# Attention inside a fused Mamba, attention and experts kernel: k copied once a group, placed by four transfers, and a group's front moved two slots ahead

## The chip, the core and the metric

The kernel runs on one core of one Trainium2 chip, as one program. The metric is the device time of one execution in microseconds (us). The core has five engines that run side by side, each its own list of instructions in order: TensorE (PE; its weight loads are shown as PEld), VectorE (DVE), ScalarE (ACT), GpSimd (POOL) and SyncE (SP, which here issues most of the DMA transfers). They wait for each other through semaphores.

## What is computed

A layer of selective state space (Mamba) and a layer of attention with experts, each added to its input, over 8 x 1024 rows of 128 numbers. The attention runs over the first axis of its input: each block of 8 rows that the kernel's masks separate, with 4 heads of 32 numbers. Cut to what matters:

```python
x = x + layernorm(mamba(layernorm(x)))          # 8192 rows x 128, f32
qkv = x @ Wqkv.T + bqkv                         # q, k, v: 128 numbers a row, 4 heads of 32
scores = einsum('bhqd,bhkd->bhqk', q, k) / sqrt(32)
o = einsum('bhqk,bhkd->bhqd', softmax(scores), v)
y = layernorm(x' + o @ Wo.T + bo) * g1 + be1    # x' is layernorm(x)
idx = argmax(y @ Wg.T)                          # one of 8 experts a row
z = layernorm(y + relu(y @ W1[idx] + b1[idx]) @ W2[idx] + b2[idx]) * g2 + be2
out = x + z
```

## The kernel before

**Stages.** The Mamba layer takes the first 823 us of the span, in 16 steps, and leaves its rows in device memory (`x_rows`). The change leaves that stage alone; of the attention, the fronts of groups 0 and 1 are done in its last steps, and those keep their order too. Then the attention runs over 16 groups of 512 rows (4 tiles of 128), numbered j = 0 to 15, and after it the experts over 72 tiles of rows sorted by expert. Experts begin 65 slots after the attention, so that the last groups' attention and the first tiles overlap.

**Slots.** The order of the work is a table by slots, written out by hand. Each engine has a function `slot(s)` and is given slots s = -9, -8, ... in turn; `due(s, q)` names the group whose stage q falls into slot s, that is j = (s - q) / 4, and `later(s, q, made)` the same for groups from `made` on. So one group begins every 4 slots, and a stage's number is its distance in slots from its group's scores (stage 0). There is no clock in it: an engine goes through its slots as fast as its waits allow, and within a slot in the order of the lines.

**A group's front** is what has to be done ahead of its scores, and the engines on which it stands, with its slot before: the rows' load from `x_rows` by SP (`load_x`, -13); their mean and variance by DVE (`b_stats`, -11); the reciprocal root by ACT (`b_root`, -10); the shift by DVE (`b_shift`, -9); the normalised rows by POOL (`norm_part`, -6); their transpose by PE and its copy by ACT (`turn_x` -5, `copy_xT` -4); q and k by PE (`project_qk`, -4); their copies with the bias by ACT (`copy_q`, `copy_k`, -3); v by PE, its copy by ACT, its part of the gate's logits by DVE (`project_v` -2, `copy_v` and `logits_of_x` -1); v's store to device memory by SP (`store_v`, 0) and its load into a block-diagonal layout (`load_v`, 1). `with_bias` (POOL, -3) makes the rows that the residual adds.

**Padded blocks.** For the scores PE takes k in blocks (`kz`) of 128 x 4 x 128 a tile: head h has its 32 partitions of k and zeros elsewhere. `copy_k` fills these, one ACTIVATE for each head:

```python
for h in range(HEADS):
    r = slice(h * HD, (h + 1) * HD)
    act.activation(kz[r, j % 2, :, h, :], a1[r, :]..., ACT.Identity, bias=w["bqkv"][r, 1:2]).then_inc(S["k_copied"], 1)
```

**After the scores** come the row maximum and subtraction (DVE, `less_max`, L1795 and L1799), the exponent (ACT), the transposed probabilities, the sum of values (PE), the division (DVE), the output projection, `residual` (DVE, L1822, stage 11), the second norm and the gate (`choose`, `place`), and from POOL four indirect writes a group that scatter rows to their experts' places (L2096). Also in this table: `load_pk` (SP, 12, four loads a group, L1405), the gate's folded weights (`fold_gate`, slots -5 and -4, DVE L1878 to L1898, PE L1569 to L1586), the early table of tiles (slots 51 to 55) and one 2 MB load of the experts' second weights in slot 8:

```python
if s == 8:
    sp.dma_start(*expert_loads[0]).then_inc(S["experts_loaded"], 16)
```

Of the kernel before, what the change touches and what calls it, by code (L numbers as in the profile page):

```python
# [20 lines left out]
ACT = mybir.ActivationFunctionType  # L21
# [4 lines left out]
P = 128  # L26
# [4 lines left out]
HEADS, HD, EXPERTS, DF = 4, 32, 8, 512  # L31
# [1252 lines left out]
def attention(nc, sem, carrier, banks, pairs, sel, ident, half_neg, w, shared, x1, v_rows, routed, expert_loads, sb, arena, front, S):  # L1284
# [19 lines left out]
    xT_second = front["xT"][:, GT * P:2 * GT * P]  # L1304
    qT = front["qT"].rearrange("p (a q) -> p a q", a=2)
    halves = arena[:, :].rearrange("p (a x) -> p a x", a=4)
    kz = halves[:, 0:2, 0:GT * HEADS * P].rearrange("p a (i h k) -> p a i h k", i=GT, h=HEADS)
# [67 lines left out]
    def roots(groups):  # L1375

        return 2 * min(groups, 2) + 3 * max(groups - 2, 0)

    def wide(pair):

        return pair[:, :, 0:2 * WIDE].rearrange("p h (i d) -> p h i d", i=2)

    def later(s, q, made):

        return [j for j in due(s, q) if j >= made]

    def sync(sp):
# [20 lines left out]
        def store_v(j):  # L1408
# [5 lines left out]
            sp.dma_start(v_rows[j % 2].rearrange("(i p) d -> p i d", p=P), vs[:, j % 2, :, :]).then_inc(S["v_stored"], 16)  # L1414

        def load_v(j):
            sp.wait_ge(S["v_stored"], 16 * (j + 1))
            sp.sem_inc(carrier, 1)
            if j < 2:
                sp.wait_ge(S["cleared"], j + 1)  # L1420
                sp.sem_inc(carrier, 1)
            else:
                sp.wait_ge(S["values_summed"], j - 1)
                sp.sem_inc(carrier, 1)
            for h in range(HEADS):
                sp.dma_start(vbd[h * BLK:(h + 1) * BLK, j % 2, :, :, h * HD:(h + 1) * HD].rearrange("k i j e -> k (i j) e"),
                             v_rows[j % 2].rearrange("(b k) d -> k b d", k=BLK)[:, :, h * HD:(h + 1) * HD])\
                  .then_inc(S[f"vbd_loaded{j % 2}"], 16)
# [13 lines left out]
        def slot(s):  # L1442
            if s == -9:
                load_x(2)
                load_x(3)
            for j in later(s, -13, 4):
                load_x(j)
            for j in later(s, 0, 1):
                store_v(j)
            if s == -9:  # L1450
                load_v(0)
            for j in later(s, 1, 1):
                load_v(j)
            for j in due(s, 12):
                load_pk(j)
            if s == 8:
                sp.dma_start(*expert_loads[0]).then_inc(S["experts_loaded"], 16)
            if s in (80, 82):
                load_pads((s - 80) // 2)
# [3 lines left out]
    def tensor(pe):  # L1463
# [16 lines left out]
        def project_v(j):  # L1480
            pe.wait_ge(S["k_copied"], HEADS * (j + 1))
            pe.wait_ge(S["lx_ready"], j)
# [7 lines left out]
        def scores(j):  # L1490
# [6 lines left out]
            pe.matmul(ps_s[:, :], mask_l[:, :], mask_r[:, :, :], start=True, stop=False)  # L1497
            pe.wait_ge(S["k_copied"], HEADS * (j + 1))
            for i in range(GT):
# [119 lines left out]
        def slot(s):  # L1619
# [10 lines left out]
            for j in due(s, 3):  # L1630
                turn_probs(j)
            for j in later(s, -2, 1):
                project_v(j)
            for j in due(s, 7):
                turn_o(j)
            for j in later(s, -4, 2):
                project_qk(j)
            for j in later(s, -5, 2):
                turn_x(j)
# [13 lines left out]
    def scalar(act):  # L1653
# [39 lines left out]
        def copy_k(j):  # L1693
            act.wait_ge(S["k_projected"], j + 1)
            for h in range(HEADS):
                r = slice(h * HD, (h + 1) * HD)
                act.activation(kz[r, j % 2, :, h, :], a1[r, :].rearrange("p (w k) -> p w k", w=GT),  # L1697
                               ACT.Identity, bias=w["bqkv"][r, 1:2]).then_inc(S["k_copied"], 1)

# [29 lines left out]
        def slot(s):  # L1729
            for j in later(s, -1, 1):  # L1730
                copy_v(j)
            for j in due(s, 4):
                copy_pT(j)
            for j in due(s, 2):
                exponent(j)
            for j in later(s, -4, 2):
                copy_xT(j)
            for j in due(s, 8):
                copy_oT(j)
            for j in later(s, -3, 2):  # L1740
                copy_q(j)
                copy_k(j)
            for j in later(s, -10, 2):
                b_root(j)
# [7 lines left out]
    def vector(dve):  # L1752
# [243 lines left out]
        def slot(s):  # L1996
# [6 lines left out]
            for j in due(s, 11):  # L2003
                residual(j)
            for j in later(s, -1, 1):
                logits_of_x(j)
# [3 lines left out]
            for j in due(s, 13):  # L2010
                r1_shift(j)
            for j in later(s, -9, 2):
                b_shift(j)
            for j in due(s, 16):
                choose(j)
            for j in due(s, 18):
                place(j)
            for j in later(s, -11, 2):
                b_stats(j)
# [20 lines left out]
    def gpsimd(pool):  # L2040
# [59 lines left out]
        def slot(s):  # L2100
            for j in later(s, -6, 2):
                norm_part(j)
# [357 lines left out]
def build(nc, x, xt, w_in_t, conv_rows, per_channel, w_x_t, w_dt_t, w_out_t, wqkv_t, bqkv, wo_t, wo_rows, wg_t, rows, biases, norm1, w1, w2,  # L2460
# [6 lines left out]
    with ExitStack() as ctx:  # L2467
# [19 lines left out]
        for name, n in TABLE:  # L2487
# [17 lines left out]
        names = """masks_cleared masks_made cleared kz_cleared x1_stored xg_loaded0 xg_loaded1 b_stats b_variance b_rstd b_normed  # L2505
            b_transposed xT_copied q_projected k_projected q_copied k_copied v_projected v_copied v_stored vbd_loaded0 vbd_loaded1
            xb_ready gap_chain weights_summed w1_folded scores max_found max_subtracted probs_ready probs_transposed pT_copied values_summed summed sums_inverted
# [110 lines left out]
```

## Time and profile before

| | |
|---|---|
| device time, median of 3 runs | 1175.82 us (1174.88 to 1180.22) |
| the profiled execution | 1173.13 us, its span 1171.4 us |
| granted clock of TensorE, mean | 0.972 |
| busy, share of the span | PE 91%, DVE 88%, ACT 83%, POOL 80% |
| Mamba stage | 0 to about 823 us |
| attention's slots begin / scores of group 0 / of group 15 | 823.7 / 828.96 / 970.02 us |
| PE without a pause in the experts | about 1040 to 1144 us |

The shares are means over stages with different limits, and most of each is the Mamba stage. For the attention the engines' own order in time between 823 and 985 us is what counts: each row of such a view is one instruction, or several alike, with its start and duration, and in brackets how long the engine had been idle and what released it. Times count from the start of the span.

### The profile page before, as it was taken

To read this page: it belongs to the slowest core of one execution; us is meant where nothing else is said; L and a number is where in the kernel's file an instruction comes from. 1 tells how busy PE (TensorE), PEld (TensorE's weight loads), DVE (VectorE), ACT (ScalarE), POOL (GpSimd) and SP (SyncE) were. 2 spreads that over 40 slices of the span, in tenths; PEclk is the share of its full clock that TensorE was granted. 3 is DMA by queue.
4 is the path that set the end of the run, shared out by engine and by line. 5 is a ranking of instruction groups with operands and counts; after the bars stand their busy time and mean duration, and the time that the engine had idled before them with its cause. 6 is when DMAs were issued, how large, how long until landed. Compare 5 with 4: busy or idle time off the path is not lost. (4 is left out here: it accounts for less than half of the span.)

```text
span 1171.4 us, 25715 instructions
## 1 busy us (share of the span) xinstructions
PE 1064.8 (91%) x8364; PEld 892.6 (76%) x8364; DVE 1028.4 (88%) x1908; ACT 977.0 (83%) x2059; POOL 938.9 (80%) x718
## 2 busy tenths in 40 slices
PE   7799999899999999999999999889898987889991
PEld 3578888788888878888788887777666667889991
DVE  5899999899999999999999999997587885758884
ACT  3889999899999999999999999986388984546672
POOL 3699999899999999999999898977347875556655
PEclk9999999999999999999999999989799998989996
DMA  7633333333433433434233333333476657757650
GB/s 197 193 112 115 104 116 116 93 119 105 117 114 100 124 101 120 123 97 120 95 119 124 103 98 97 119 128 99 110 167 161 166 150 212 235 191 241 222 194 27
DMA packets 151746, 156.52 MB, mean 134 GB/s; under 512 B 47136, under 2 KB 97058, under 8 KB 151614
## 3 DMA queue, kind: packets, MB, share of 16 engines
q1 hardware_dynamic: 146270, 142.24, 40.7%
q0 software_dynamic: 5344, 12.63, 3.2%
q8 instruction: 69, 1.13, 0.4%
q14 instruction: 63, 0.52, 0.1%
HBM read 111.36 MB, written 23.20 MB: 115 GB/s over the span
## 5 line engine op out<-in xcount | busy, mean ns | idle before, releaser
L1151 POOL TENSOR_TENSOR cm<-rows_or_blocks 128x1024 f32<-128x1024 f32 x256 | 604.0, 2370 | 66.4 <-DVE rows_or_blocks L986 64.7
L986 DVE TENSOR_TENSOR_SCAN rows_or_blocks<-abuf,hstate,bank_pair 128x512 f32<-128x512 f32 x512 | 612.0, 1261 | 18.8 <-PE bank_pair L512 6.6
L535 PE MATMUL bank_pair<-ident,cm 128*128 128x128 f32 x2048 | 252.6, 273 | 1.2 <-POOL cm L1151 1.2
L535 PEld LDWEIGHTS bank_pair<-ident,cm 128*128 128x128 f32 x2048 | 229.6, 140 | 10.7 <-issue 8.5
L782 ACT ACTIVATE abuf<-xg_or_delta,aneg 128x512 f32<-128x512 f32 x256 | 166.8, 714 | 5.0 <-DVE xg_or_delta L966 2.8
L782 ACT ACTIVATE abuf<-delta,aneg 128x512 f32<-128x512 f32 x256 | 166.4, 713 | 5.2 <-DVE rows_or_blocks L986 5.2
L515 PE MATMUL bank_pair<-ident,ub 128*128 128x128 f32 x1024 | 136.0, 275 | 11.1 <-ACT ub L793 6.8
L515 PEld LDWEIGHTS bank_pair<-ident,ub 128*128 128x128 f32 x1024 | 117.5, 142 | 29.6 <-issue 19.5
L430 PE MATMUL bank_pair<-xnT,rows_or_blocks 128*128 128x512 f32 x256 | 125.1, 605 | 4.6 <-DVE xnT L959 2.6
L2431 POOL DMA_INDIRECT out<-res,tokens x71 | 70.0, 985 | 54.2 <-DVE res L2405 38.9
L793 ACT ACTIVATE ub<-vs_or_uT,bT 128x256 f32<-128x256 f32 x256 | 108.7, 498 | 0.2
L793 ACT ACTIVATE ub<-uT,bT 128x256 f32<-128x256 f32 x256 | 108.6, 497 | 0.1
L2096 POOL DMA_INDIRECT routed<-pk,desti x64 | 63.6, 994 | 27.4 <-issue 14.2
L2283 PE MATMUL bank_pair<-w,hT 128*128 x568 | 81.2, 287 | 2.1 <-issue 1.4
L2259 PE MATMUL bank_pair<-d_yT,w_of_tile 128*128 128x128 f32 x568 | 79.4, 285 | 0.0
L2283 PEld LDWEIGHTS bank_pair<-w,hT 128*128 128x128 f32 x568 | 71.5, 197 | 3.7 <-issue 2.7
L2259 PEld LDWEIGHTS bank_pair<-d_yT,w_of_tile 128*128 128x128 f32 x568 | 73.1, 201 | 0.3
L430 PEld LDWEIGHTS bank_pair<-xnT,rows_or_blocks 128*128 128x128 f32 x256 | 43.9, 195 | 32.7 <-issue 29.7
L2310 ACT ACTIVATE hT<-bank_pair 128x512 f32<-128x512 f32 x71 | 42.2, 594 | 30.2 <-PE bank_pair L2259 20.9
L497 PEld LDWEIGHTS bank_pair<-ident,bT 128*128 128x128 f32 x320 | 38.6, 137 | 33.5 <-issue 29.6
L512 PEld LDWEIGHTS bank_pair<-bdiag,uT 128*128 128x128 f32 x384 | 48.5, 197 | 13.2 <-issue 11.2
L512 PEld LDWEIGHTS bank_pair<-bdiag,vs_or_uT 128*128 128x128 f32 x384 | 47.1, 191 | 12.4 <-issue 10.2
(300 smaller groups left out, 1939.4 us busy)
## 6 DMA issues: line engine op xcount, KB each, us to landing
rows_or_blocks<-c_rows SPq DMA_DIRECT2D x256, 256.0 KB, 3.2
w_of_tile<-w SPq DMA_DIRECT2D x71, 256.0 KB
rows_or_blocks<-routed SPq DMA_DIRECT2D x71, 128.5 KB
xT_and_rstd<-in_xt SPq DMA_DIRECT2D x16, 257.5 KB, 3.6
xres<-in_x SPq DMA_DIRECT2D x16, 256.0 KB, 4.1
x_rows<-x1t SPq DMA_DIRECT2D x16, 256.0 KB, 3.6
xg_or_delta<-x_rows SPq DMA_DIRECT2D x16, 256.0 KB
v_rows<-vs_or_uT SPq DMA_DIRECT2D x16, 256.0 KB
```

The costliest lines, as they stand in the source:

```text
L430: mm = pe.matmul(bank_xc(f, c)[:, :], w_tap[:, k, c * P:(c + 1) * P], xnT[:, parity(f), k:k + HALF], start=k == 0, stop=k == TAPS - 1)
L512: mm = pe.matmul(dst, uT[parity(g)][:, j, c * P:(c + 1) * P], bdiag[:, ring_of(g, n), j, :], start=True, stop=True)
L515: mm = pe.transpose(dst, ub[:, n // 2 % 2, j, c * P:(c + 1) * P], ident[:, :])
L535: mm = pe.matmul(ps_y[j // 2][:, (j % 2 * CH + c) * P:(j % 2 * CH + c + 1) * P], cm[:, n % CM_RING, c, j * P:(j + 1) * P], ident[:, :], is ...
L782: e = act.activation(abuf[:, n % RING, c, :], delta[parity(g)][:, c, :], ACT.Exp, scale=aneg[:, c, n:n + 1])
L793: i = act.activation(ub[:, n // 2 % 2, j, :], uT[parity(g)][:, j, :], ACT.Copy, scale=bT[:, parity(g), j, n:n + 1])
L986: dve.tensor_tensor_scan(hbuf[:, n % RING, c, :], abuf[:, n % RING, c, :], ps_bx[n % 2 * CH + c][:, :], hstate[:, bass.ds(g * (NST * CH) + ...
L1151: pool.tensor_tensor(cm[:, n % CM_RING, :, :], hbuf[:, n % RING, :, :], c, ALU.mult).then_inc(s_cm, 1)
L2096: pool.indirect_dma_start(out=routed[:, :], out_offset=bass.IndirectOffsetOnAxis(ap=desti[:, j % DEEP, i:i + 1], axis=0), in_=pk[:, j % DE ...
L2259: mm = pe.matmul(ps_h[t % 2][:, k * P:(k + 1) * P], w1[:, t % W1_RING, k * P:(k + 1) * P], yT[:, t % YT_RING, :], start=True, stop=True)
L2283: mm = pe.matmul(dst, hT[:, t % 2, k, :], w["w2"][:, bass.ds(e[t], 1), k, :].rearrange("p o d -> p (o d)"), start=False, stop=k == DF // P ...
L2431: pool.indirect_dma_start(out=out[:, :], out_offset=bass.IndirectOffsetOnAxis(ap=tokens[:, q % 2, i:i + 1], axis=0), in_=res[:, q % 2, i, ...
```

## The change

`copy_k` becomes one ACTIVATE over 128 partitions into a new buffer `kT`, and a new function `place_k` on SP, in slot -4, lays it into the blocks by four transfers of 64 KB from on-chip memory to on-chip memory. The scores from group 2 on wait for these transfers (`k_placed`), and `copy_k` from group 3 on waits until the group before has been placed, as `kT` is one buffer. All the stages of the front named above move two slots ahead, but for `load_v` and `with_bias`. `copy_k` so stands in slot -5, and `load_x` in slot -15. Groups 0 and 1 are as before.

```diff
         def slot(s):
             if s == -9:
                 load_x(2)
                 load_x(3)
-            for j in later(s, -13, 4):
+            for j in later(s, -4, 2):
+                place_k(j)
+            for j in later(s, -15, 4):
                 load_x(j)
-            for j in later(s, 0, 1):
+            for j in later(s, -2, 1):
                 store_v(j)
...
+        def place_k(j):
+            sp.wait_ge(S["k_copied"], k_copies(j + 1))
+            sp.sem_inc(carrier, 1)
+            sp.wait_ge(S["scores"], j - 1)
+            sp.sem_inc(carrier, 1)
+            for h in range(HEADS):
+                r = slice(h * HD, (h + 1) * HD)
+                sp.dma_start(kz[r, j % 2, :, h, :], kT[r, :].rearrange("p (w k) -> p w k", w=GT))\
+                  .then_inc(S["k_placed"], 16)
...
         def scores(j):
...
-            pe.wait_ge(S["k_copied"], HEADS * (j + 1))
+            if j < 2:
+                pe.wait_ge(S["k_copied"], k_copies(j + 1))
+            else:
+                pe.wait_ge(S["k_placed"], 16 * HEADS * (j - 1))
...
         def copy_k(j):
             act.wait_ge(S["k_projected"], j + 1)
-            for h in range(HEADS):
-                r = slice(h * HD, (h + 1) * HD)
-                act.activation(kz[r, j % 2, :, h, :], a1[r, :].rearrange("p (w k) -> p w k", w=GT),
-                               ACT.Identity, bias=w["bqkv"][r, 1:2]).then_inc(S["k_copied"], 1)
+            if j >= 3:
+                act.wait_ge(S["k_placed"], 16 * HEADS * (j - 2))
+            act.activation(kT[:, :], a1[:, :], ACT.Identity, bias=w["bqkv"][:, 1:2]).then_inc(S["k_copied"], 1)
...
-            for j in later(s, -2, 1):
+            for j in later(s, -4, 1):
                 project_v(j)
...
-            for j in later(s, -4, 2):
+            for j in later(s, -6, 2):
                 project_qk(j)
...
-            for j in later(s, -11, 2):
+            for j in later(s, -13, 2):
                 b_stats(j)
             if s in (-5, -4):
                 fold_gate(s + 5)
...
-            for j in later(s, -6, 2):
+            for j in later(s, -8, 2):
                 norm_part(j)
```

The other stages of the front move by two in the same way. The lines of the changed kernel stand 5 to 19 lower in the file.

On DVE, where the attention's slots begin, the kernel before folds the gate (L1878 to L1890) and then takes group 2's mean and variance (L1755, L1760):

```order
L1878 TENSOR_SCALAR gate_folded<-w_g,norm_cols 128x8
L1879 MEMSET b_eps 128x1
L1880 MEMSET one_over_d 128x1
L1885 TENSOR_TENSOR w_qkv<-gate_folded,bank_pair 128x8
L1889 COPY w_o<-bank_pair 128x8
L1890 COPY logit_constants<-bank_pair 128x16
L1755 BN_STATS b_stat<-xg_or_delta 128x6 x4
L1760 BN_AGGR b_mv<-b_stat 128x2 x4
L1896 TENSOR_TENSOR row_params<-row_params,bank_pair 128x128
L1898 TENSOR_TENSOR logit_constants<-logit_constants,bank_pair 128x8
```

Now group 2's mean and variance (L1774, L1779) stand ahead of the second step of the gate (L1904):

```order
L1897 TENSOR_SCALAR gate_folded<-w_g,norm_cols 128x8
L1898 MEMSET b_eps 128x1
L1899 MEMSET one_over_d 128x1
L1774 BN_STATS b_stat<-xg_or_delta 128x6 x4
L1779 BN_AGGR b_mv<-b_stat 128x2 x4
L1904 TENSOR_TENSOR w_qkv<-gate_folded,bank_pair 128x8
L1908 COPY w_o<-bank_pair 128x8
L1909 COPY logit_constants<-bank_pair 128x16
L1785 SCALAR_TENSOR_TENSOR b_shift<-b_mv,b_rstd 128x4
L1915 TENSOR_TENSOR row_params<-row_params,bank_pair 128x128
L1917 TENSOR_TENSOR logit_constants<-logit_constants,bank_pair 128x8
```

What moved: `b_stats(2)`, which waits for the load of group 2's rows, from behind the columns that PE's folded weights wait for to ahead of the first of them.

On SP, from `load_x(4)` on, the kernel before has store and load of v (L1414, L1426), the rows' loads (L1395) and the 2 MB load of weights (L1457):

```order
L1395 DMA xg_or_delta<-x_rows 128x1x512
L1414 DMA v_rows<-vs_or_uT 128x4x128
L1426 DMA rows_or_blocks<-v_rows 32x16x32 x4
L1395 DMA xg_or_delta<-x_rows 128x1x512
L1414 DMA v_rows<-vs_or_uT 128x4x128
L1457 DMA w<-in_w 128x32x128
L1426 DMA rows_or_blocks<-v_rows 32x16x32 x4
L1395 DMA xg_or_delta<-x_rows 128x1x512
L1414 DMA v_rows<-vs_or_uT 128x4x128
L1405 DMA pk<-x_rows 128x1x128 x4
```

Now the same stretch holds the placing of k (L1428) of groups 2 and 3; the others are load_x L1400, store_v L1419, load_v L1441 and the weights L1474:

```order
L1400 DMA xg_or_delta<-x_rows 128x1x512
L1419 DMA v_rows<-vs_or_uT 128x4x128
L1428 DMA rows_or_blocks<-kT 32x4x128 x4
L1400 DMA xg_or_delta<-x_rows 128x1x512
L1441 DMA rows_or_blocks<-v_rows 32x16x32 x4
L1419 DMA v_rows<-vs_or_uT 128x4x128
L1428 DMA rows_or_blocks<-kT 32x4x128 x4
L1474 DMA w<-in_w 128x32x128
L1400 DMA xg_or_delta<-x_rows 128x1x512
L1441 DMA rows_or_blocks<-v_rows 32x16x32 x4
```

What moved: the 2 MB load stands behind the placing of group 3, and behind it, with nothing between, comes `load_x(6)`; before, it stood behind `store_v(2)`, and `load_v(2)` was between it and `load_x(6)`.

## Rows read from the trace of the kernel before

**Rows 1.** Timeline of POOL, 921 to 931: start, duration, line, idle before it and releaser.

```profile
921.15 1.28 POOL L2069 TENSOR_TENSOR xb<-xn_or_u,row_params 128x512 f32<-128x512 f32 x1
...
923.41 0.99 POOL L2096 DMA_INDIRECT routed<-pk,desti  x1 [0.84 <-POOL pk L2086]
...
930.47 1.29 POOL L2069 TENSOR_TENSOR xb<-xn_or_u,row_params 128x512 f32<-128x512 f32 x1
```

**Rows 2.** Timeline of ACT, 914 to 924.

```profile
914.50 0.69 ACT L1691 ACTIVATE qT_or_xc<-bank_pair,b_qkv 128x512 f32<-128x512 f32 x1 [0.31 <-issue]
915.36 2.79 ACT L1697 ACTIVATE rows_or_blocks<-bank_pair,b_qkv 32x512 f32<-32x512 f32 x4 [0.17 <-issue]
...
923.80 0.69 ACT L1691 ACTIVATE qT_or_xc<-bank_pair,b_qkv 128x512 f32<-128x512 f32 x1 [0.31 <-issue]
```

**Rows 3.** Timeline of DVE, 870 to 953.

```profile
870.13 0.69 DVE L1822 TENSOR_TENSOR r<-bank_pair,xb 128x512 f32<-128x512 f32 x1 [0.24 <-DVE desti L1872]
...
921.63 0.83 DVE L1766 SCALAR_TENSOR_TENSOR b_shift<-b_mv,b_rstd 128x4 f32<-128x4 f32 x1
...
947.49 0.69 DVE L1822 TENSOR_TENSOR r<-bank_pair,xb 128x512 f32<-128x512 f32 x1 [0.24 <-issue]
...
952.67 0.17 DVE L1930 COPY early_tiles<-bank_pair 128x8 f32<-128x8 f32 x1 [1.06 <-issue]
```

**Rows 4.** Line L1766, both shifts: count, shortest, median and longest in ns.

```profile
L1766 DVE SCALAR_TENSOR_TENSOR b_shift<-b_mv,b_rstd x30: 127/158/1018, 830.1 to 1000.7; 128x4 f32<-128x4 f32 x30
```

**Rows 5.** Timeline of DVE, 824 to 858.

```profile
824.50 0.16 DVE L1885 TENSOR_TENSOR w_qkv<-gate_folded,bank_pair 128x8 f32<-128x8 f32 x1 [0.49 <-PE bank_pair L1569]
...
828.07 0.86 DVE L1755 BATCH_NORM_STATS2 b_stat<-xg_or_delta 128x6 f32<-128x128 f32 x4
829.08 0.38 DVE L1760 BATCH_NORM_AGGREGATE b_mv<-b_stat 128x2 f32<-128x6 f32 x4
...
857.17 0.69 DVE L1795 TENSOR_REDUCE mx<-bank_pair 128x16 f32<-128x512 f32 x1
```

**Rows 6.** Timeline of PE, 829 and 982.

```profile
828.96 0.60 PE L1497 MATMUL bank_pair<-mask_r,mask_l 4*128 4x512 bf16 x1
...
982.46 0.48 PE L2247 MATMUL bank_pair<-ident,rows_or_blocks 128*128 128x128 f32 x1 [1.60 <-DMA w_of_tile<-w]
```

**Rows 7.** Timeline of SP, 823 to 854 (start and duration of issues).

```profile
823.70 1.23 SPq L1395 DMA_DIRECT2D xg_or_delta<-x_rows  x2
...
844.77 0.76 SPq L1457 DMA_DIRECT2D w<-in_w  x1
846.78 6.81 SPq L1426 DMA_DIRECT2D rows_or_blocks<-v_rows  x4
853.71 0.60 SPq L1395 DMA_DIRECT2D xg_or_delta<-x_rows  x1
```

**Rows 8.** DMA issues of the page, with microseconds from issue to landing.

```profile
xres<-in_x SPq DMA_DIRECT2D x16, 256.0 KB, 4.1
```

**Rows 9.** Timeline of ACT, 838 to 849: copy_k of groups 2 and 3.

```profile
838.64 2.79 ACT L1697 ACTIVATE rows_or_blocks<-bank_pair,b_qkv 32x512 f32<-32x512 f32 x4 [0.17 <-PE bank_pair L1478]
...
848.93 2.79 ACT L1697 ACTIVATE rows_or_blocks<-bank_pair,b_qkv 32x512 f32<-32x512 f32 x4 [0.17 <-PE bank_pair L1478]
```

**Rows 10.** Line L1457, the 2 MB load: landing.

```profile
DMA to landing us min/median/max: 10.0/10.0/10.0
```

**Rows 11.** Timeline of SP, 910 to 917: a group's issues.

```profile
910.82 0.38 SPq L1414 DMA_DIRECT2D v_rows<-vs_or_uT  x1
911.76 2.03 SPq L1405 DMA_DIRECT2D pk<-x_rows  x4
913.97 2.59 SPq L1426 DMA_DIRECT2D rows_or_blocks<-v_rows  x4
916.97 0.52 SPq L1395 DMA_DIRECT2D xg_or_delta<-x_rows  x1
```

**Rows 12.** Line L1426, load_v: count, shortest, median and longest issue in ns.

```profile
L1426 SPq DMA_DIRECT2D rows_or_blocks<-v_rows x64: 303/488/3952, 825.1 to 974.1; - x64
```

More of the change, by code:

```diff
@@ L1305, in attention @@
     qT = front["qT"].rearrange("p (a q) -> p a q", a=2)
+    kT = sb("kT", [P, GT * P])
     halves = arena[:, :].rearrange("p (a x) -> p a x", a=4)
@@ L1377, in roots, with k_copies @@
         return 2 * min(groups, 2) + 3 * max(groups - 2, 0)
+    def k_copies(groups):
+        return HEADS * min(groups, 2) + max(groups - 2, 0)
     def wide(pair):
@@ L1497, in scores @@
             pe.matmul(ps_s[:, :], mask_l[:, :], mask_r[:, :, :], start=True, stop=False)
-            pe.wait_ge(S["k_copied"], HEADS * (j + 1))
+            if j < 2:
+                pe.wait_ge(S["k_copied"], k_copies(j + 1))
+            else:
+                pe.wait_ge(S["k_placed"], 16 * HEADS * (j - 1))
             for i in range(GT):
@@ L1635, in slot @@
                 turn_o(j)
-            for j in later(s, -4, 2):
+            for j in later(s, -6, 2):
                 project_qk(j)
-            for j in later(s, -5, 2):
+            for j in later(s, -7, 2):
                 turn_x(j)
@@ L1729, in slot @@
         def slot(s):
-            for j in later(s, -1, 1):
+            for j in later(s, -3, 1):
                 copy_v(j)
@@ L1735, in slot @@
                 exponent(j)
-            for j in later(s, -4, 2):
+            for j in later(s, -6, 2):
                 copy_xT(j)
@@ L1739, in slot @@
                 copy_oT(j)
-            for j in later(s, -3, 2):
+            for j in later(s, -5, 2):
                 copy_q(j)
                 copy_k(j)
-            for j in later(s, -10, 2):
+            for j in later(s, -12, 2):
                 b_root(j)
@@ L2004, in slot @@
                 residual(j)
-            for j in later(s, -1, 1):
+            for j in later(s, -3, 1):
                 logits_of_x(j)
@@ L2011, in slot @@
                 r1_shift(j)
-            for j in later(s, -9, 2):
+            for j in later(s, -11, 2):
                 b_shift(j)
@@ L2505, in build @@
         names = """masks_cleared masks_made cleared kz_cleared x1_stored xg_loaded0 xg_loaded1 b_stats b_variance b_rstd b_normed
-            b_transposed xT_copied q_projected k_projected q_copied k_copied v_projected v_copied v_stored vbd_loaded0 vbd_loaded1
+            b_transposed xT_copied q_projected k_projected q_copied k_copied k_placed v_projected v_copied v_stored vbd_loaded0 vbd_loaded1
             xb_ready gap_chain weights_summed w1_folded scores max_found max_subtracted probs_ready probs_transposed pT_copied values_summed summed sums_inverted
```

## The prediction

> **What bounds the kernel now.** I read the busy shares and the chain of waits first, and left them quickly: both mix the Mamba stage, which the change does not touch, with the attention. What counts is the stretch from 823 to 985 us, so I read each engine's rows there in order of time, and asked of each pause whether another engine released it.
>
> From group 4 on the attention keeps a steady period. On GpSimd (POOL) the same instruction, `with_bias`, returns after 930.47 - 921.15 = 9.32 us, and in between the reader is to see work back to back: four indirect writes of about 1 us each, and pauses such as the 0.84 whose releaser is POOL's own copy [rows 1]. ScalarE (ACT) returns to `copy_q` after 923.80 - 914.50 = 9.30 us, also nearly full, and 2.79 us of it are the four activations of `copy_k` [rows 2]. VectorE (DVE) runs with it: its `b_shift` took 0.83 us at 921.63, while the median of that line is 0.16 us [rows 3, 4]. It ends where POOL's `with_bias`, 921.15 + 1.28, ends [rows 1]. So one shift a group waits out a POOL instruction, and DVE's own period is about 9.32 - 0.67 = 8.65 us. Three engines are within 8% of each other, and the one without any pause that another releases is POOL.
>
> **Steady state: nothing.** One activation over 128 partitions does what four did; by the row of `copy_q`, which has the same shape, it costs 0.69 instead of 2.79 us, so ACT loses 2.10 us a group [rows 2]. This gain is hidden by POOL: its instructions are the same in number and kind, and its period stays 9.32 us, whatever ACT does. The new wait of the scores for the four transfers has its cover in the order: k is copied in slot -5 and used in slot 0, 5 slots of about 2.3 us (9.32 / 4) or 11.6 us, against some 3 us of issue and a landing of about 4.1 (what a 256 KB load takes [rows 8]). Without that cover each us of it would cost a us a group.
>
> DVE's waiting `b_shift` bears on what it could win if POOL let it. The Trainium skill, "SBUF — State Buffer", section "Who interferes with whom", says that a DVE instruction with two on-chip inputs contends with a GpSimd instruction that reads that memory, and that the lock is held for the whole instruction. The 0.83 us row agrees; by the rule the 0.67 us stay lost as long as the two fall together, so the catch-up below would go by POOL's period and not by DVE's.
>
> **The start: later.** `b_stats(2)` now stands ahead of the second step of the gate on DVE (L1885 before), and it waits for group 2's rows. These are issued at 823.70 [rows 7]; a load of 256 KB lands 4.1 us later in the median [rows 8], at 827.8, and in the kernel before the statistics ran at 828.07, so they had landed by then [rows 5]. The statistics take 829.08 + 0.38 - 828.07 = 1.39 us. So L1885 goes from 824.50 to 829.2: +4.7 us (1.4 if the load had landed at once, 5.0 if it lands at 828.07). PE's folded weights, and behind them in its order the first scores, before at 828.96 [rows 6], wait for that column: 833.7. Behind this DVE instruction everything else of DVE is queued, so all engines start the attention that much later.
>
> **The 2 MB load: later still, and in the way.** Before, SP issued it at 844.77, behind `store_v(2)` [rows 7]. Now it stands behind `place_k(3)`, which waits for `copy_k(3)`. That copy moves from slot 9 to slot 7; slots 5 and 9 began their copies at 838.64 and 848.93 [rows 9], so slot 7 is at 843.8, plus the 4.7 of the start 848.5, done at 849.2. Four issues at 0.6 us each (2.03 / 4 to 2.59 / 4 by the two kinds of four transfers that SP issues now [rows 11]) are 2.4, so the 2 MB are issued at 851.6. They took 10.0 us to land [rows 10]: 861.6. Right behind them stands `load_x(6)`, and in DVE's order its statistics now stand ahead of `less_max(3)`. Before, `load_v(2)` was between them, and SP needed 6.81 us for its four issues instead of 2.59, until 853.71 [rows 7, 11]: what is queued behind the 2 MB is held. I take it that `load_x(6)` lands behind them, its own eighth of their size being 10.0 / 8 = 1.25 us: 862.9, statistics to 864.3, and `less_max(3)` goes from 857.17 [rows 5] to 864.3, +7.1 us. This contains the 4.7 of the start.
>
> The Trainium skill, "DMA: Bandwidth & Descriptors", section "Queues, rings and completion order", says that on each DMA engine descriptors are consumed in ring order, though a later one may finish its write first. It speaks for the holding, as the 6.81 us do; no run here shows yet how long a load of rows behind the 2 MB takes.
>
> Without holding, `load_x(6)`, issued at 852.4, would land at 856.5, and `less_max(3)` could run at 857.9 (+0.7); the start's delay alone gives +4.7. For that case I take the middle, about +3.
>
> **Recovery: some.** From `less_max(3)` on DVE is full, so residual(2) moves with it. From residual(2) to residual(10) the kernel before took 947.49 - 870.13 = 77.36 us [rows 3]. At POOL's period 8 groups take 74.6, so 2.8 are recovered. At DVE's own period it would be 69.2, and 8.2 recovered. I take POOL's.
>
> **The end: a little earlier.** `project_qk(14)` no longer stands on PE ahead of the early table's second sum, and the pause of 1.06 us before L1930 on DVE goes [rows 3]: -1.0. `store_v(15)` stands two slots earlier on SP, ahead of the issue of the experts' first weights, for which PE waited 1.60 us at 982.46 [rows 6]: up to -1.6. What is late next there is the rest of group 15's chain, so these are most, not least.
>
> **Sum.** Against the profiled execution (1173.13 us, 2.7 below the median of 1175.82): 0 + 7.1 - 2.8 - 1.0 - 1.6 = +1.7 us. On the median: 1177.5 us. The unknown ends: 8.2 recovered instead of 2.8 gives -3.7; nothing won at the end gives +4.3; the later loads of the start, each now ahead of a maximum in DVE's order, may add about half a load, 2 us. So the case by itself reaches from 1172 to 1182.
>
> **Rivals.** First, the 2 MB hold up nothing: 3 - 2.8 - 1.0 - 1.6 = -2.4: 1173.4 us. For it: on its own a load of rows takes 4.1 us, and sixteen engines serve the ring. Against: the 6.81 us.
>
> Second, the other side: SP becomes the bound. A group's issues on SP last 0.38 + 2.03 + 2.59 + 0.52 = 5.52 us, and the pauses between these rows, from its waits, 0.56 + 0.18 + 0.41 = 1.15 [rows 11]; four more at x us each make 6.67 + 4x, over POOL's 9.32 where x passes 0.66. The nearest rows are 0.51 and 0.65 each, the median of `load_v` is 0.49 and its longest 3.95 [rows 12]. At 0.80 the period is 9.87, and over 12 groups +6.6: with the +1.7, 1184.1 us. For it: the margin is small and the added transfers are many small pieces. Against: both rows are under the point, and the pauses are partly slack.
>
> Third, ACT was the bound after all. If POOL's pauses, as the one of 0.84 [rows 1], are waits in disguise, the period falls to DVE's 8.65: 0.67 x 13 = 8.7 us less, and 1177.5 - 8.7 = 1168.8 us. For it: ACT's 9.30 equals POOL's 9.32. Against: the releaser named is POOL's own copy, not ACT.
>
> **Chances.** Forecast 0.50; the 2 MB hold nothing 0.18; SP the bound 0.22; ACT the bound 0.10. About 0.5% (5.9 us) is what a measurement of this kernel can tell from no change. Faster than 1169.9: ACT's 0.10 and a little of the others, 0.12. Slower than 1181.7: SP's 0.22 and the forecast's own upper end, 0.25. Within: 0.63. The range from 1170 to 1186 leaves ACT's case out below and SP's beyond x = 0.85 above; the likeliest case alone is 1172 to 1182.
>
> **What would show it.** Right: L1904 on DVE begins near 829, the first scores near 833.7; the issue of the 2 MB near 851.6, and a pause on DVE before group 6's statistics that a DMA ends; `with_bias` on POOL every 9.32 us from group 5 on, with ACT idle some 2 us a group; the pauses at 952.67 and 982.46 gone. Wrong: a period of POOL under 9 us (ACT's case); place_k's issues of over 0.66 us each, with scores that wait for SP (SP's case); `less_max(3)` before 861 (the 2 MB hold nothing).

## The result, and where the time went

The changed kernel takes 1190.22 us (median of 10 runs, 1185.90 to 1194.92), against 1177.03 us for the kernel before beside it: 13.2 us slower, ratio 1.0115 with a 95% interval of 1.0095 to 1.0134. The prediction was 1177.5 us, 1170 to 1186: the time lies outside, above. Of its four cases the second rival, SP as the bound, came nearest with 1184.1.

The page of the changed kernel, its first part (busy time, share of the span, instructions):

```profile
span 1187.5 us, 25770 instructions
PE 1064.8 (90%) x8364; PEld 893.9 (75%) x8364; DVE 1028.6 (87%) x1908; ACT 950.0 (80%) x2017; POOL 939.9 (79%) x718
```

ACT does 27 us less than before (977.0), as the change says; the other engines' work is the same. So everything else is waiting, and that is read from the engines' rows in order of time. Three stretches of it follow. Rows give times from the start of the span; where the text counts from the start of the slots, that is the gate's first column on DVE (L1878 before at 823.67, L1897 now at 823.83).

**The start.** DVE, then PE (start, duration, line, what it writes and reads, idle before and its releaser):

```profile
827.53 0.87 DVE L1774 BATCH_NORM_STATS2 b_stat<-xg_or_delta 128x6 f32<-128x128 f32 x4 [3.36 <-DMA xg_or_delta<-x_rows]
828.84 0.13 DVE L1904 TENSOR_TENSOR w_qkv<-gate_folded,bank_pair 128x8 f32<-128x8 f32 x1
```

```profile
833.28 0.60 PE L1514 MATMUL bank_pair<-mask_r,mask_l 4*128 4x512 bf16 x1
```

Answering [rows 5, 6]: DVE stands 3.36 us for group 2's rows, the gate's second step begins at 828.84 instead of 824.50, and the first scores at 833.28 instead of 828.96.

**The 2 MB load.** SP's issues, then DVE:

```profile
849.57 2.79 SPq L1428 DMA_DIRECT2D rows_or_blocks<-kT  x4
852.83 0.77 SPq L1474 DMA_DIRECT2D w<-in_w  x1
853.73 5.36 SPq L1400 DMA_DIRECT2D xg_or_delta<-x_rows  x1
859.29 3.75 SPq L1441 DMA_DIRECT2D rows_or_blocks<-v_rows  x4
863.23 1.43 SPq L1419 DMA_DIRECT2D v_rows<-vs_or_uT  x1
```

```profile
865.23 0.87 DVE L1774 BATCH_NORM_STATS2 b_stat<-xg_or_delta 128x6 f32<-128x128 f32 x4 [8.31 <-DMA xg_or_delta<-x_rows]
...
868.19 0.69 DVE L1814 TENSOR_REDUCE mx<-bank_pair 128x16 f32<-128x512 f32 x1
```

The single issue of `load_x(6)` behind the 2 MB takes 5.36 us, where its kind takes 0.52 [rows 11], and the two issues behind it are long too. DVE waits 8.31 us for those rows, and the maximum of group 3 comes at 868.19 instead of 857.17 [rows 5]. The 2 MB themselves took 11.2 us to land, until 864.0, and DVE starts on the rows 1.2 us later. Their line, L1474:

```profile
DMA to landing us min/median/max: 11.2/11.2/11.2
```

**The steady groups.** SP from `store_v` of one group to that of the next:

```profile
912.83 1.43 SPq L1419 DMA_DIRECT2D v_rows<-vs_or_uT  x1
914.45 2.60 SPq L1428 DMA_DIRECT2D rows_or_blocks<-kT  x4
917.17 2.47 SPq L1410 DMA_DIRECT2D pk<-x_rows  x4
919.77 0.55 SPq L1400 DMA_DIRECT2D xg_or_delta<-x_rows  x1
920.67 2.12 SPq L1441 DMA_DIRECT2D rows_or_blocks<-v_rows  x4
922.97 0.61 SPq L1419 DMA_DIRECT2D v_rows<-vs_or_uT  x1
```

Against [rows 11], the four issues of the placing have been added, and one issue now follows another from group to group. Summed over all of SP's rows from 880 to 950 us, issuing takes 63.6 of the 70 us; in the kernel before it took 40.2. The waits of the stretch 870 to 960 us (who waited for whom: us in total, times, longest) name SP's transfers:

```profile
PE bank_pair L1540 <- DMA rows_or_blocks<-v_rows: 9.3, 5, 2.9
DVE b_stat L1774 <- DMA xg_or_delta<-x_rows: 8.3, 8, 1.9
SPq L1423 <- ACT kT L1717: 0.2, 1, 0.2
```

SP itself waited 0.2 us in 90: it is the engine that is behind. The scores wait nowhere for `k_placed`; what is late are the transfers that stand behind the placing, the loads of v and of rows.

TensorE's clock fell too. From 880 to 950 us the granted clock was 1.00 before, the upper of its two levels (2.4 GHz), and is 0.95 now: it falls to the lower level (1.2 GHz) for 3.4 us twice, each time behind a wait of PE for v (2.36 us before 895.65, 2.89 before 937.36). In the run below with the 2 MB in slot -9 it is 0.98, and the period stays at 10.06 us. What the clock alone costs was not separated.

The residuals of groups 2 and 10 on DVE, against [rows 3]:

```profile
880.47 0.69 DVE L1841 TENSOR_TENSOR r<-bank_pair,xb 128x512 f32<-128x512 f32 x1 [0.24 <-DVE desti L1891]
...
962.38 0.69 DVE L1841 TENSOR_TENSOR r<-bank_pair,xb 128x512 f32<-128x512 f32 x1 [0.24 <-DVE desti L1891]
```

The growth of the delay, in these two profiled executions, in us from the start of the slots:

| | before | after | late by |
|---|---|---|---|
| scores of group 0 | 5.3 | 9.5 | 4.2 |
| maximum of group 3 | 33.5 | 44.4 | 10.9 |
| residual of group 2 | 46.5 | 56.6 | 10.1 |
| residual of group 10 | 123.8 | 138.5 | 14.7 |
| residual of group 15 | 171.0 | 186.4 | 15.4 |
| end of the span | 347.7 | 363.7 | 16.0 |

So 10 to 11 us are lost by group 3, another 4.6 between the residuals of groups 2 and 10 (8 groups at 10.24 instead of 9.67 us), and 1.3 behind. The medians differ by 13.2 instead of 16; the profiled execution of the kernel before, 1173.13 us, is a little below the fastest of its timed runs, 1174.61.

### The profile page after: what moved, and what is told of

Its sections match the earlier page's. It is cut to its first block and busy times, and to the rows that moved or that the text cites. A ratio compares the mean times of both kernels' runs of the same rounds, so it can differ in the third digit from the quotient of the medians.

```text
span 1187.5 us, 25770 instructions
## 1 busy us (share of the span) xinstructions
PE 1064.8 (90%) x8364; PEld 893.9 (75%) x8364; DVE 1028.6 (87%) x1908; ACT 950.0 (80%) x2017; POOL 939.9 (79%) x718
## 5 line engine op out<-in xcount | busy, mean ns | idle before, releaser
L515 PE MATMUL bank_pair<-ident,ub 128*128 128x128 f32 x1024 | 136.0, 275 | 11.3 <-ACT ub L793 6.9
L2450 POOL DMA_INDIRECT out<-res,tokens x71 | 70.2, 988 | 56.6 <-DVE res L2424 41.3
L2115 POOL DMA_INDIRECT routed<-pk,desti x64 | 64.1, 1001 | 27.0 <-issue 12.4
L2278 PE MATMUL bank_pair<-d_yT,w_of_tile 128*128 128x128 f32 x568 | 77.0, 279 | 0.0
L2278 PEld LDWEIGHTS bank_pair<-d_yT,w_of_tile 128*128 128x128 f32 x568 | 70.5, 195 | 0.1
L497 PEld LDWEIGHTS bank_pair<-ident,bT 128*128 128x128 f32 x320 | 38.6, 137 | 33.5 <-issue 29.6
```

What stands on the lines that cost most here:

```text
L515: mm = pe.transpose(dst, ub[:, n // 2 % 2, j, c * P:(c + 1) * P], ident[:, :])
L2115: pool.indirect_dma_start(out=routed[:, :], out_offset=bass.IndirectOffsetOnAxis(ap=desti[:, j % DEEP, i:i + 1], axis=0), in_=pk[:, j % DE ...
L2278: mm = pe.matmul(ps_h[t % 2][:, k * P:(k + 1) * P], w1[:, t % W1_RING, k * P:(k + 1) * P], yT[:, t % YT_RING, :], start=True, stop=True)
L2450: pool.indirect_dma_start(out=out[:, :], out_offset=bass.IndirectOffsetOnAxis(ap=tokens[:, q % 2, i:i + 1], axis=0), in_=res[:, q % 2, i, ...
```

## Experiments

Theory: SP's number of issues is the bound of the steady groups, and the start is made late by two moves, `b_stats(2)` ahead of the gate and `load_x(6)` behind the 2 MB. Rivals: the transfers' own traffic costs, or the shift of the front does. Ratios are to the kernel before on the same chip.

**Without the placing** (`e1_no_place`)

```diff
-            for j in later(s, -4, 2):
-                place_k(j)
...
-            else:
-                pe.wait_ge(S["k_placed"], 16 * HEADS * (j - 1))
...
-            if j >= 3:
-                act.wait_ge(S["k_placed"], 16 * HEADS * (j - 2))
```

> The changed kernel without the four transfers of place_k and the two waits on them (scores wait for copy_k alone, so k of the groups from 2 on never reaches the blocks). Theory 'SP is the bound': SP is left with 5.5 us of issues a group, the period of a group goes back from about 10.2 us to POOL's 9.32, load_x(6) is no longer behind place_k, and the time is 1177 to 1182 us (some of the start stays: b_stats(2) is still ahead of the gate). Rival 'the order of the front and the start cost it': the period comes back only in part and the time stays over 1186 us. Rival 'ACT was the bound of the kernel before': the period falls under 9 us and the time under 1170 us.

Measured: 1174.39 us, ratio 0.9988 (0.9974 to 1.0003). The whole loss is gone, and a little more than I expected. This kernel leaves k out of the blocks, so its output is wrong and its rows may go to other experts; from residual 15 to the end it takes 176.9 us, the kernel before 176.8, so that does not bear on the time. POOL, the same instruction as [rows 1]:

```profile
904.12 1.28 POOL L2081 TENSOR_TENSOR xb<-xn_or_u,row_params 128x512 f32<-128x512 f32 x1
906.37 1.00 POOL L2108 DMA_INDIRECT routed<-pk,desti  x1 [0.84 <-ACT b_rstd L1670]
913.41 1.29 POOL L2081 TENSOR_TENSOR xb<-xn_or_u,row_params 128x512 f32<-128x512 f32 x1
```

The period is 9.29 us, POOL's again: with ACT relieved and SP free, the steady period is what it was. But the first scores are 4.0 us late and the maximum of group 3 4.3 (the issue of `load_x(6)` behind the 2 MB takes 5.61 us here too), and then residuals 2 to 10 take 72.7 us instead of 77.4, so that residual 10 is 1.2 us early. So a front that is 4 us late is made good where SP is free; in the changed kernel it is not.

**Twice as many transfers, the same bytes** (`e2_eight`)

```diff
+                for half in (0, 2):
+                    sp.dma_start(kz[r, j % 2, half:half + 2, h, :],
+                                 kT[r, half * P:(half + 2) * P].rearrange("p (w k) -> p w k", w=2))
```

> The changed kernel with place_k as eight transfers of 32 KB instead of four of 64 KB: the same bytes and the same pieces, twice the issues on SP. Theory 'SP is the bound, by its number of issues': four more issues at 0.5 to 0.65 us lengthen each group by 2.0 to 2.6 us, over 12 to 14 groups 24 to 36 us: 1214 to 1226 us. Rival 'the transfers themselves (bytes, landing) are what costs': under 1195 us.

Measured: 1223.19 us, ratio 1.0394 (1.0358 to 1.0429): 33 us over the changed kernel, inside the range of the first theory. The residuals of groups 2 to 10 stand 12.69 us apart, 2.45 more than with four transfers. SP's row for one group:

```profile
907.83 5.14 SPq L1429 DMA_DIRECT2D rows_or_blocks<-kT  x8
```

Half the size each, 0.64 us each: the price goes by the number of issues, and bytes alone are ruled out, since they did not change.

**The loads of `load_pk` issued by ACT** (`e3_pk_act`)

```diff
+        def load_pk(j):
...
+            for i in range(GT):
+                act.dma_start(pk[:, j % DEEP, i, D:2 * D], x1_g[j][:, :, i * D:(i + 1) * D])\
```

> The changed kernel with the four loads of load_pk issued by ACT instead of SP, in the same slot. Theory 'SP is the bound': SP keeps about 7.7 us of issues a group and is below 9.32, ACT has 2.1 us a group to spare for four issues; the period goes to about 9.3 to 9.6 us and the time to 1178 to 1184 us. Rival 'the transfers themselves cost, whoever issues them': 1188 to 1192 us.

Measured: 1188.99 us, ratio 1.0107 (1.0083 to 1.0132): my number missed, it is no faster than the changed kernel. The trace says why. The period did fall, to 9.30 us from residual 2 to 10, as expected; but the maximum of group 3 is late as before (46.1 us from the start of the slots, 44.4 in the changed kernel), ACT stood still there for 10.42 us (8.67 in the changed kernel),

```profile
869.41 0.30 ACT L1662 ACTIVATE b_rstd<-b_mv,b_eps 128x4 f32<-128x4 f32 x1 [10.42 <-DVE b_mv L1777]
```

and residual 2 comes at 61.6 instead of 56.6. Of the 7.5 us that the groups from residual 2 to 10 gave, 5.0 were lost ahead of them and 2.5 between residuals 10 and 15 (50.4 us instead of 47.9). Only 1.7 of the 5.0 stand at the maximum of group 3; where the rest comes from is not shown. So the hold behind the 2 MB had to be taken away by itself.

**The shift alone** (`e9_shift_only`): the front two slots ahead, k copied by four activations into the blocks.

```diff
+            for h in range(HEADS):
+                r = slice(h * HD, (h + 1) * HD)
+                act.activation(kz[r, j % 2, :, h, :], a1[r, :].rearrange("p (w k) -> p w k", w=GT),
+                               ACT.Identity, bias=w["bqkv"][r, 1:2]).then_inc(S["k_copied"], 1)
```

> Only the second half of the change: the front two slots further ahead, but copy_k by four activations into the blocks as before, no kT and no place_k. Theory 'SP is the bound, and ACT's 2.1 us a group are hidden by POOL': the same as the changed kernel without place_k, within 3 us: 1177 to 1183 us, with a period of 9.32 us. Rival 'the shift is what costs': over 1186 us. If ACT's four activations count, this is slower than the run without place_k by more than 5 us.

Measured: 1185.69 us, ratio 1.0080 (1.0054 to 1.0106). My theory's number missed here: the shift with the single copy and no placing is 11.3 us faster than with the four copies. ACT's rows:

```profile
907.97 0.69 ACT L1706 ACTIVATE qT_or_xc<-bank_pair,b_qkv 128x512 f32<-128x512 f32 x1 [1.22 <-PE bank_pair L1489]
908.82 2.79 ACT L1712 ACTIVATE rows_or_blocks<-bank_pair,b_qkv 32x512 f32<-32x512 f32 x4 [0.17 <-issue]
...
917.96 0.69 ACT L1706 ACTIVATE qT_or_xc<-bank_pair,b_qkv 128x512 f32<-128x512 f32 x1 [1.22 <-PE bank_pair L1489]
```

The period is 9.99 us, and ACT's own: it now stands 1.22 us a group ahead of `copy_q`, where it stood 0.31 before [rows 2]. Moved by two slots, `copy_q` follows `copy_xT` directly, and PE's projection of q lies between the two in full; before, `copy_oT` and the roots of a norm lay there. So the shift makes ACT the bound at 10 us, and the single copy is what pays for the shift.

**The single copy and the placing alone** (`e10_place_only`): the slots of the kernel before, `place_k` in slot -2.

```diff
+            for j in later(s, -2, 2):
+                place_k(j)
             for j in later(s, -13, 4):
                 load_x(j)
```

> Only the first half of the change: k copied once and placed by four transfers (SP, slot -2), the front in the slots of the kernel before. Theory 'SP is the bound': SP's list is as long as in the changed kernel, so the period is about 10 us again, without the start's loss: 1182 to 1188 us. Theory 'the placing costs only because of where it stands': 1175 to 1180 us. If the scores wait for the landing of the transfers (two slots are 4.6 us, a load takes about 4), the time is over 1190 us and PE waits for k_placed.

Measured: 1194.60 us, ratio 1.0137 (1.0103 to 1.0171): the slower of the two halves, with residuals 10.92 us apart. It falls to the third line of the expectation: PE's scores wait for the placed k in every second group or so,

```profile
926.50 1.08 PE L1522 MATMUL bank_pair<-rows_or_blocks,qT_or_xc 128*32 128x128 f32 x32 [1.71 <-DMA rows_or_blocks<-kT]
```

which they never do in the changed kernel. Each half of the change is slower than the kernel before; the shift is the cover of the placing, as the prediction had it.

**The gate ahead again** (`e5_fold_first`)

```diff
+            if s in (-5, -4):
+                fold_gate(s + 5)
             for j in later(s, -13, 2):
                 b_stats(j)
-            if s in (-5, -4):
-                fold_gate(s + 5)
```

> The changed kernel with the second step of the gate ahead of b_stats(2) on DVE again, nothing else. Theory 'the start is a cost of its own, 4.3 us': the first scores go from 833.3 back to about 829, everything behind them moves with it, SP keeps its long period, and the time falls by 3 to 5 us, to 1185 to 1187 us. Rival 'the start is absorbed, since SP is the bound from place_k(3) on': less than 1.5 us, 1189 to 1191 us.

Measured: 1187.46 us, ratio 1.0094 (1.0059 to 1.0128); 5 runs, 1187.0 to 1194.0. The median is 2.8 us under the changed kernel's, but the intervals overlap: by its time not decided. In the trace the first scores come 6.3 us from the start of the slots instead of 9.5 (before: 5.3), and the maximum of group 3 still waits for `load_x(6)`. What is left of the delay is `b_stats(2)` ahead of the copies L1908 and L1909.

**The 2 MB where SP is idle** (`e6_w2_early`)

```diff
             if s == -9:
                 load_v(0)
+                sp.dma_start(*expert_loads[0]).then_inc(S["experts_loaded"], 16)
...
-            if s == 8:
-                sp.dma_start(*expert_loads[0]).then_inc(S["experts_loaded"], 16)
```

> The changed kernel with the 2 MB load issued in slot -9, behind load_v(0), where SP stands idle for some 9 us, instead of slot 8 behind place_k(3). Theory 'load_x(6) is held behind the 2 MB': the maximum of group 3 goes from 868.2 back to about 862 to 863, as in the run without place_k, and 5 to 6 us are won at once; SP's period of 10.2 us stays: 1184 to 1186 us. Rival 'the 2 MB hold nothing, SP's issues alone are late there': at most 1 us, 1189 to 1191 us.

Measured: 1184.55 us, ratio 1.0058 (1.0039 to 1.0076): 5.7 us won. SP, then DVE:

```profile
830.28 0.76 SPq L1469 DMA_DIRECT2D w<-in_w  x1
838.69 0.54 SPq L1400 DMA_DIRECT2D xg_or_delta<-x_rows  x1
...
854.34 0.55 SPq L1400 DMA_DIRECT2D xg_or_delta<-x_rows  x1
```

```profile
858.19 0.84 DVE L1773 BATCH_NORM_STATS2 b_stat<-xg_or_delta 128x6 f32<-128x128 f32 x4
...
861.13 0.69 DVE L1813 TENSOR_REDUCE mx<-bank_pair 128x16 f32<-128x512 f32 x1
```

The issue of `load_x(6)` takes 0.55 us instead of 5.36, DVE has no wait ahead of its statistics, and the maximum of group 3 stands 35.7 us from the start of the slots instead of 44.4. SP's long period stays: the residuals are 10.06 us apart. Of the 8.7 us, 5.7 show in the time: residual 15 is 10.0 us earlier, but from there to the end this execution takes 180.9 us instead of 177.2. Why is not shown.

**All three** (`e7_all`): `load_pk` by ACT, the gate ahead, the 2 MB in slot -9; the diffs are those above.

> The changed kernel with three edits together: load_pk issued by ACT, the gate ahead of b_stats(2), and the 2 MB load in slot -9. Theory 'three costs that add up (start 4.3, the 2 MB some 6, SP's issues some 5)': the period is POOL's 9.3 us, the start is as before, and the time is 1173 to 1180 us, no better than the kernel before by more than 3 us since POOL sets the period. Rival 'the placing itself costs, by its traffic': over 1184 us.

Measured: 1173.83 us (9 runs), ratio 0.9962 (0.9933 to 0.9991). 16.4 us under the changed kernel and level with the kernel before: the 0.4% below it are less than the 0.5% that the prediction takes a measurement to tell from no change, though the interval ends just under 1. The maximum of group 3 stands 33.4 us from the start of the slots (before: 33.5), and the residuals 9.28 us apart. The placing is still all there, so its traffic isn't what cost. Taken singly the three edits gave 1.2, 2.8 (not decided) and 5.7 us, 9.7 in all: together they give more than the sum, so each alone was in part covered by what the other two had left. Which covers which was not taken apart.

**The same 2 MB move in the kernel before** (`e13_w2_before`)

> The kernel before with the 2 MB load in slot -9 behind load_v(0) instead of slot 8. Theory 'the 2 MB cost only where a load of rows stands right behind them': within 2 us of the kernel before, 1175 to 1178 us. Rival 'they cost wherever SP has to issue behind them (6.81 instead of 2.6 us for load_v(2))': 3 to 5 us less, 1172 to 1174 us.

Measured: 1174.80 us, ratio 1.0001 (0.9986 to 1.0017). Nothing: before, no load of rows stood right behind the 2 MB.

**Which engine makes the 9.3 us** (`e8_ids_all`, `e12_ids_before`, `e17_dve_all`, `e15_dve_ids`). The edit on POOL, in the first two:

```diff
+            for j in due(s, 19):
+                copy_ids(j)
...
             for j in due(s, 21):
                 rows_due(j)
```

The edit on DVE, in the last two:

```diff
-            for i in range(GT):
+            for i in range(GT if j < 2 else 2):
                 b = dve.bn_stats(st[:, i, :], src(i))
```

> The changed kernel with the three edits of the run before (load_pk by ACT, the gate ahead of b_stats(2), the 2 MB load in slot -9) and a fourth: POOL copies a group's row numbers two slots ahead of its first scatter instead of right before it, so that it no longer stands 0.84 us waiting for its own copy. Theory 'POOL's own work sets 9.3 us a group': the period falls to 8.5 to 8.8 us, where DVE (8.65) is next, and the time to 1164 to 1170 us. Rival 'POOL's pauses are waits for others': the pause comes back at another instruction, the period stays at 9.2 to 9.3 us and the time at 1172 to 1176 us.

> The kernel before with that fourth edit alone. Here ACT still copies k by four activations and needs 9.3 us a group with 0.5 to 0.7 of pauses. Theory 'ACT stands right behind POOL': the period falls by 0.1 to 0.4 us only and the time by 1 to 4 us, to 1173 to 1176 us, less than the same edit wins where k is copied once. Rival 'ACT's four activations are nowhere near the bound': the period falls to 8.5 to 8.8 us and the time to 1168 to 1171 us.

> The run with three edits (load_pk by ACT, gate ahead, 2 MB in slot -9) with the same lighter DVE, so that POOL keeps its pause of 0.84 us. Theory 'POOL's instructions and pauses make 9.3 us a group and bound it by themselves': the period stays at 9.2 to 9.35 us with DVE idle, and the time within 3 us of 1174 us. Theory 'DVE alone sets the period, POOL only follows': the period falls under 8.9 us and the time to 1163 to 1169 us.

> The run with four edits (load_pk by ACT, gate ahead, 2 MB in slot -9, row numbers copied early) with DVE lightened: from group 2 on, both norms of a group take new statistics of two of its four tiles and keep the other two tiles' from the groups before, four statistics and four aggregations fewer a group, some 1.2 us. Theory 'DVE, not POOL, sets the period of about 9.3 us there': the period of a group falls to 8.4 to 8.6 us, where POOL without its pause of 0.84 would stand, and the time by 7 to 11 us, to 1161 to 1166 us. Theory 'POOL's chain of waits sets it, whatever DVE does': the period stays at 9.2 to 9.3 us, and the time within 3 us of 1172 us.

With the row numbers copied early on top of the three edits: 1171.86 us, ratio 0.9980 (0.9961 to 0.9998), period 9.41 us. Nearest to the rival, whose lower end was 1172 us: the pause of 0.84 is gone and others of 0.4 to 1.6 us have come, at another instruction,

```profile
906.03 0.23 POOL L2093 TENSOR_TENSOR logits<-logits_unscaled,b_rstd 128x32 f32<-128x32 f32 x1 [1.28 <-issue]
906.34 0.26 POOL L2096 TENSOR_TENSOR logits<-logits,logit_constants 128x32 f32<-128x32 f32 x1
906.75 1.01 POOL L2114 DMA_INDIRECT routed<-pk,desti  x1 [0.15 <-issue]
907.77 0.20 POOL L2102 COPY pk<-idt 128x4 int32<-128x4 int32 x1
908.13 0.98 POOL L2114 DMA_INDIRECT routed<-pk,desti  x1 [0.16 <-issue]
```

while DVE, from 885 to 945 us, waits 3.5 us of 60. In the kernel before, the same edit gives 1176.90 us, ratio 1.0022 (1.0003 to 1.0041), and a period of 9.89: no gain at all, the theory's 1 to 4 us not there either. The lighter DVE leaves out the new statistics of two tiles in four, so the output is wrong. With DVE lightened and POOL's pause kept (three edits): 1171.18 us, ratio 0.9962 (0.9945 to 0.9979), and POOL,

```profile
919.73 1.28 POOL L2085 TENSOR_TENSOR xb<-xn_or_u,row_params 128x512 f32<-128x512 f32 x1
920.95 0.19 POOL L2102 COPY pk<-idt 128x4 int32<-128x4 int32 x1
921.98 1.00 POOL L2112 DMA_INDIRECT routed<-pk,desti  x1 [0.84 <-DVE hot_h L1871]
...
929.05 1.29 POOL L2085 TENSOR_TENSOR xb<-xn_or_u,row_params 128x512 f32<-128x512 f32 x1
```

keeps 9.32 us with 1.2 us a group less work on DVE. DVE does not show this as idle time:

```profile
928.72 1.67 DVE L1863 TENSOR_TENSOR eq<-logits,lmax 128x32 f32<-128x32 f32 x1
```

In the run with three edits alone this instruction took 0.38 us on average from 885 to 941; now it takes 1.54, and ends at 930.39 where POOL's `with_bias`, 929.05 + 1.29, ends, as `b_shift` did in [rows 1, 3]. So DVE goes by POOL, and a wait stands inside the duration of a busy row. That POOL keeps 9.3 us whether DVE is light or not is what the first theory of that run said; that its list alone holds the period is not shown, since the period did not fall without the pause. The releaser named for the pause varies (POOL's copy, DVE, ACT's root) while its 0.84 us do not. With both lightened: 1175.13 us, ratio 0.9996 (0.9976 to 1.0015), period 9.55. Neither number held: the time is just over 3 us from 1172 and the period between the two; no engine is full there, and POOL, ACT and PE all show waits. What sets 9.3 us once POOL and DVE are both shorter stays open.

## Why the prediction was wrong, step by step

**Which case.** The forecast needed SP to stay under POOL's 9.32 us. The step that failed is the price of a placed transfer, x: taken as 0.6 us, with the deciding point put at 0.66 by the SP rival. From 880 to 950 us its mean is 21.7 / 28 = 0.78 us, with the small pauses inside a row of four, as in the prediction's own rows. The median of an issue alone over the kernel is 0.62, near the value taken, but some issues take far longer:

```profile
L1428 SPq DMA_DIRECT2D rows_or_blocks<-kT x56: 601/616/1996, 842.4 to 976.2; - x56
```

A bound is fed by the mean, and I had read a usual value. The rival's sum with 0.78 is 6.67 + 4 x 0.78 = 9.79; the measured 10.24 (8 groups) has 0.45 more, because the other issues got longer too: `load_pk` 0.71 each over the same stretch (0.60 before) and `store_v` 0.71 (0.38), while the four of `load_v` took 2.11 instead of 2.59. The rival had the mechanism, and 0.22 was too low for a margin of 0.06 us in x. Its 1184.1 is still 6.1 us short, and its sign, scores that wait for SP, did not come: PE waits for v and DVE for rows.

**The start: +4.7 predicted, +4.3 measured** for the first scores. Right, with the load landing at 827.53 at the latest.

**The 2 MB: +7.1 predicted, +11.0 measured** on the maximum of group 3. The holding is right, as the run with the 2 MB in slot -9 shows (8.7 us of that maximum come back). The size was off by 3.9 us, in three places: the 2 MB were issued at 852.83 and not 851.6 (1.2 us), they took 11.2 us to land and not 10.0 (1.2 us), and six small instructions of the gate's biases (L1922 to L1931, 866.54 to 868.16) stand between group 6's statistics and the maximum, which I let follow at once (1.6 us). That `load_x(6)` lands one eighth of the 2 MB's time, 1.25 us, behind them came out: 864.0 and 865.23. The Trainium skill, "DMA: Bandwidth & Descriptors", section "Queues, rings and completion order", has descriptors consumed in ring order on each DMA engine; the trace agrees in that a load of a usual 4 us [rows 8] was there 11.5 us after its issue began, 1.2 us behind the 2 MB, with the issue itself held for 5.36.

**Recovery: -2.8 predicted, +4.6 measured** from residual 2 to 10. This is the step on which the sign turned: it presumed POOL's period, and SP's was longer. Where SP is free, without the placing, 4.7 us are recovered. The kernel before was also not steady from group 4 on, as I read it: its residuals 3 and 4 stand 12.4 us apart, and only from 7 to 10 do they come every 9.3.

**ACT's gain hidden in the steady state: half right.** Without the placing, and with ACT relieved, the period is POOL's 9.29 us, as I wrote. But I priced the single copy at nothing without pricing the shift on ACT, and the two are tied: the shift alone takes ACT from 9.30 to 9.99 us a group. I had moved ACT's instructions without asking what stands between `copy_xT` and `copy_q` afterwards. The ACT rival is ruled out by that 9.29. The period of 8.65 us at its end, DVE's own, is met nowhere: with POOL's pause gone the period did not go there.

**The cover of the scores' wait: right.** They don't wait for `k_placed` in the changed kernel, and do where the shift is left out.

**The end: -2.6 predicted, +1.2 measured** from residual 10 to the end of the span (223.9 before, 225.1 after), the stretch in which both pauses lay. Both are gone from the rows, and others have come in their place, as a wait of 3.05 us of DVE ahead of residual 12 at 983.70; I had said that the 2.6 were most, not least, but took them whole. The +1.2 is not to be read closely: the stretch from residual 15 to the end alone took 173.1 us in one run (row numbers early) and 181.7 in another (the placing alone).

The terms as they came, on the spans of the profiled pair: 11.0 - 0.7 + 4.6 + 1.2 = 16.1 us, against 7.1 - 2.8 - 2.6 = 1.7. The -0.7 lies between the maximum of group 3 and residual 2, which I took to move together.

## What to carry to other kernels

An engine that only issues transfers has a budget too: add up its issues a period, at their mean and not their median, before giving it more, and see what queues behind them; here 0.78 us an issue, four times a group, turned an engine with 43% to spare into the bound. When a stage moves in a hand-written order, look on every engine at what the moved instruction now stands directly behind: a 256 KB load behind a 2 MB one, the gate's column behind a statistic that waits for its rows, a copy of q directly behind the copy that PE's projection of q still needs. And a large load belongs where the queue is idle and nothing urgent follows: 5.7 us here. A lighter engine need not show idle time: a wait can stand inside one of its instructions, as the 1.67 us row above.

## What was not expected of the hardware

The issue of a transfer is not of constant length: `load_x` took 0.52 us in the steady groups and 5.36 us behind the 2 MB. Transfers of 32 KB took 0.64 us each to issue in the row shown, those of 64 KB 0.65 (2.60 / 4). Issuing from ACT relieved SP at little cost once the 2 MB were out of the way; the Trainium skill, "DMA: Bandwidth & Descriptors", section "Issuing engines are not separate DMA queues", says that starting transfers from several engines saves only the sequencer's time to start them. That agrees with the runs: the traffic was the same, and this time was what the kernel lacked.
